# One layer of polar attention and butterfly feed-forward: bounds first on VectorE, rstd on ScalarE behind the third logarithm, feed-forward steps in halves in other slots

## The edit

- Prologue: VectorE takes the bounds of units 2 to 4 earlier (bound 2 before softplus 1, bound 4 before the maximum of the scales). ScalarE takes exponentials and logarithms in turn, the root of units 0 and 1 comes behind the logarithm of unit 3, and the exponentials of the scales behind the last logarithm. TensorE takes mean square 0 before amplitudes 2 to 4, mean squares 2 to 4 and all values before spread 1; unit 3's phases go to another bank.
- GpSimd makes the whole up direction (low, then middle stages) before the down direction, and signals each.
- `up_turn`, `down_mid` and `down_lo` are each split in two halves; all feed-forward steps get other slots, and VectorE takes the up steps and the high up stages between the splits of the units instead of behind them. The values are copied out ahead of `normalise(1)`, and `normalise` of units 2, 3 and 4 is done ahead of unit 2's turn.
- Tail: the bias matmul of `y` 1 is done ahead of `x1_turn` 1, and 10 and 5 warming matmuls become 5 and 4.

```diff
-SPREAD_AT = ((("spread", 2), 0), (("spread", 3), 1), (("spread", 4), 7))
-
-STEPS = ((("up_lo", 0), 19), (("up_lo", 1), 20), (("up_mid", 0), 21), (("up_mid", 1), 22), (("up_turn",), 28), (("o_turn", 0), 32),
-         (("down_mid",), 34), (("attn_turn", 0), 35), (("wo", 0), 36), (("down_lo",), 37), (("x1_turn", 0), 40))
+STEPS = ((("spread", 2), 0), (("spread", 3), 1), (("spread", 4), 5), (("up_lo", 0), 7), (("up_lo", 1), 8), (("up_mid", 0), 12), (("up_mid", 1), 13),
+         (("up_turn", 0), 24), (("up_turn", 1), 25), (("down_mid", 0), 27), (("down_mid", 1), 28), (("down_lo", 0), 30), (("down_lo", 1), 31), (("o_turn", 0), 34),
+         (("attn_turn", 0), 35), (("wo", 0), 36), (("x1_turn", 0), 39))
...
-    spreads = [("spread", u) for u in range(2, NU)]
     end_order = [("o_turn", 1), ("attn_turn", 1), ("wo", 1), ("y", 0), ("x1_turn", 1)]
-    misc_order = spreads + [s for s, n in STEPS] + end_order
+    misc_order = [s for s, n in STEPS] + end_order
+    early = [s for s, n in STEPS if s[0] in ("spread", "up_lo", "up_mid")]
     misc = {s: (i % 2, i // 2) for i, s in enumerate(misc_order)}
 
...
-    place_at = dict(SPREAD_AT)
-    place_at.update(STEPS)
+    place_at = dict(STEPS)
...
-            return (ps_m[:, 0, :], ps_m[:, 1, :], ps_o[:, 0, :], ps_s[:, 3, :], ps_o[:, 1, :])[u]
+            return (ps_m[:, 0, :], ps_m[:, 1, :], ps_o[:, 0, :], ps_s[:, 0, :], ps_o[:, 1, :])[u]
...
                     full(s, ins)
                 elif k in ("down_mid", "down_lo"):
                     if k == "down_mid":
-                        pe.wait_ge(mid_ready, 1)
+                        pe.wait_ge(mid_ready, 2)
                         pe.wait_ge(down_hi_done, 2)
                     else:
-                        taken(("down_mid",))
+                        pe.wait_ge(lo_ready, 2)
+                        taken(("down_mid", s[1]))
                     m = fill(s)
                     wide = mid_wide if k == "down_mid" else lo_wide
-                    for b in range(HB):
-                        ins = by_strips(m[:, b * D:(b + 1) * D], wide[:, 1, b, :], down_feat[:, b, :])
+                    for i in (0, 1):
+                        b = 2 * s[1] + i
+                        ins = by_strips(m[:, i * D:(i + 1) * D], wide[:, 1, b, :], down_feat[:, b, :])
                     full(s, ins)
                 elif k == "up_turn":
                     pe.wait_ge(up_hi_done, 2)
                     m = fill(s)
-                    for b in range(HB):
-                        ins = by_strips(m[:, b * P:(b + 1) * P], up_feat[:, b, 0:D], ident[:, :])
+                    for i in (0, 1):
+                        ins = by_strips(m[:, i * P:(i + 1) * P], up_feat[:, 2 * s[1] + i, 0:D], ident[:, :])
                     full(s, ins)
                 elif k == "o_turn":
                     t = s[1]
...
-                    taken(("down_lo",))
+                    taken(("down_lo", 1))
                     taken(("x1_turn", s[1]))
                     pe.wait_ge(tail_loaded, 16 * 3)
                     pe.wait_ge(consts_ready, 2)
-                    m = fill(s) if s[1] == 0 else y_bank(1)
-                    pe.matmul(m[:, 0:D], bias_ones[:, :], out_bias_sb[:, :], start=True, stop=False)
+                    m = y_bank(s[1])
+                    if s[1] == 0:
+                        fill(s)
+                        pe.matmul(m[:, 0:D], bias_ones[:, :], out_bias_sb[:, :], start=True, stop=False)
                     pe.matmul(m[:, 0:D], x1T[:, s[1] * P:(s[1] + 1) * P], ident[:, :], start=False, stop=False)
                     for b in range(HB):
...
             def scores(sl):
                 if sl.n == 0:
                     pe.wait_ge(edge_ready, 1)
-                    pe.wait_ge(msq_log, 1)
+                    pe.wait_ge(tanh_done, 4)
                     pe.wait_ge(normed, 1)
                     keep_warm(ps_s[:, 0, :], WARM)
                     pe.wait_ge(first_placed, 16 * 2 * len(PRODUCTS))
...
                 step(("attn_turn", 1))
                 step(("wo", 1))
                 step(("y", 0))
-                keep_warm(ps_o[:, 0, :], 10)
+                keep_warm(ps_o[:, 0, :], 5)
+                pe.matmul(y_bank(1)[:, 0:D], bias_ones[:, :], out_bias_sb[:, :], start=True, stop=False)
                 step(("x1_turn", 1))
-                keep_warm(ps_o[:, 0, :], 5)
+                keep_warm(ps_o[:, 0, :], 4)
                 taken(("x1_turn", 1))
                 for b in range(HB):
                     pe.matmul(hidden_bank(1, b), up_w[:, b * P:(b + 1) * P], x1T[:, P:NQ], start=True, stop=True).then_inc(hid_made, 1)
...
             amplitudes(1)
             pe.wait_ge(phi_w_loaded, 16)
             phases(0)
+            pe.wait_ge(heads_ready, 1)
+            mean_squares(0)
             amplitudes(2)
             amplitudes(3)
             amplitudes(4)
-            pe.wait_ge(heads_ready, 1)
-            pe.wait_ge(amp_sum, 1)
-            mean_squares(0)
             mean_squares(1)
             phases(1)
             pe.wait_ge(strips_ready, 1)
+            phases(2)
             pe.wait_ge(amp_sum, 2)
             spread(spread_bank(0), 0).then_inc(spread_made, 1)
-            phases(2)
-            pe.wait_ge(amp_sum, 4)
             phases(3)
             pe.wait_ge(amp_sum, NU)
             phases(4)
-            pe.wait_ge(flag_ready, 1)
-            flag = pe.value_load(shifted[0:1, 0:1])
+            for u in range(2, NU):
+                mean_squares(u)
             pe.wait_ge(v_w_loaded, 16)
             make_values(3)
             pe.wait_ge(tanh_done, 1)
             make_values(0)
             make_values(4)
-            pe.wait_ge(tanh_done, 4)
-            for u in range(2, NU):
-                mean_squares(u)
+            pe.wait_ge(tanh_done, 2)
             make_values(1)
+            pe.wait_ge(tanh_done, 3)
+            make_values(2)
             pe.wait_ge(tanh_done, 5)
             spread(spread_bank(1), 1).then_inc(spread_made, 1)
-            make_values(2)
+            pe.wait_ge(flag_ready, 1)
+            flag = pe.value_load(shifted[0:1, 0:1])
             with pe.If(flag < 1):
                 attention(after)
                 finish()
             with pe.If(flag > 0):
-                for s in spreads:
+                for s in early:
                     step(s)
                 row_maxima()
-                attention({n: [s for s in after[n] if s not in spreads] for n in after})
+                attention({n: [s for s in after[n] if s not in early] for n in after})
                 finish()
 
         @block.scalar
...
             soft_exp(0)
             soft_exp(1)
             soft_log(0)
+            soft_exp(2)
             soft_log(1)
-            soft_exp(2)
+            soft_exp(3)
             soft_log(2)
-            soft_exp(3)
             soft_exp(4)
+            soft_log(3)
+            rms_of(0)
+            soft_log(4)
             act.wait_ge(scales_split, 1)
             act.activation(q_scale[:, :], q_scale[:, :], ACT.Exp)
-            act.activation(head_scale[:, :], head_scale[:, :], ACT.Exp).then_inc(q_scale_exp, 1)
-            act.wait_ge(flag_ready, 1)
-            flag = act.value_load(shifted[0:1, 0:1])
-            rms_of(0)
-            soft_log(3)
-            soft_log(4)
+            act.activation(head_scale[:, :], head_scale[:, :], ACT.Exp).then_inc(scales_exp, 1)
             act.preload_act_table_set(TABLE_SIN_TANH)
             for u in range(NU):
                 tanh(u)
                 sines(u)
             act.preload_act_table_set(TABLE_EXP_LN)
             rms_of(1)
+            act.wait_ge(flag_ready, 1)
+            flag = act.value_load(shifted[0:1, 0:1])
             with act.If(flag < 1):
                 exps(False)
                 gelus()
...
@@ -759,8 +760,6 @@
             link(pool.tensor_scalar(under[:, :], over[:, :], 0.0, None, ALU.is_equal))
             pool.tensor_tensor(q_scale[:, :], q_scale[:, :], under[:, :], ALU.mult).then_inc(scales_split, 1)
 
-            pool.memset(v_ext[:, :, :, HD:VW], 1.0).then_inc(ones_ready, 1)
-
             def square(u):
                 pool.wait_ge(amp_sum, u + 1)
                 pool.tensor_tensor(soft[:, UNITS[u]], amp[:, UNITS[u]], amp[:, UNITS[u]], ALU.mult).then_inc(squared_late, 1)
@@ -784,32 +783,27 @@
             def widen(f, ready, d):
                 for b in range(HB):
                     ins = f(d, b)
-                if d:
-                    ins.then_inc(ready, 1)
-                else:
-                    link(ins)
-
-            pool.wait_ge(q_scale_exp, 1)
+                ins.then_inc(ready, 1)
+
+            square(2)
+            pool.wait_ge(scales_exp, 1)
             pool.tensor_scalar(head_scale[:, :], head_scale[:, :], DOWN, None, ALU.mult)
             pool.tensor_scalar(q_scale[:, :], q_scale[:, :], Q_UP / math.sqrt(HD), None, ALU.mult).then_inc(scales_ready, 1)
-            square(2)
+            square(3)
+            square(4)
```

(88 more changed lines are left out.)

## The program it belongs to

```python
def attention(x, Wq_amp, Wk_amp, Wq_phi, Wk_phi, Wv, Wo, score_log_scale):   # x: (1, 2048, 128), 16 heads of 8
    q_amp, k_amp = (split_heads(softplus(x @ W.T)) for W in (Wq_amp, Wk_amp))
    q_phi, k_phi = (split_heads(pi * tanh(x @ W.T)) for W in (Wq_phi, Wk_phi))
    q_amp = q_amp / sqrt(mean(q_amp ** 2, -1) + 1e-6)
    k_amp = k_amp / sqrt(mean(k_amp ** 2, -1) + 1e-6)
    scores = (q_amp cos(q_phi) . k_amp cos(k_phi) + q_amp sin(q_phi) . k_amp sin(k_phi)) / sqrt(8)
    scores = where(causal, scores * exp(score_log_scale)[head], -inf)
    return (softmax(scores) @ v) @ Wo.T

def ffn(x, W_exp, b_exp, up_weights, up_bias, down_weights, W_con, b_con, down_bias):   # hidden width 512
    h = butterfly(x @ W_exp + b_exp, up_weights)       # 9 stages, stage i mixes indices 2**i apart
    h = gelu(h + up_bias)
    return butterfly(h, down_weights) @ W_con + b_con + down_bias

x = layernorm(x + attention(x, ...))
x = layernorm(x + ffn(x, ...))
```

## Baseline

| | us |
|---|---|
| median of 3 runs | 106.1 (105.92 to 106.45) |
| profiled execution | 106.77 |
| its span, slowest core | 105.2 (cores 100.0 to 105.2) |
| TensorE matmul busy | 82.7 (79%) |
| VectorE busy | 60.0 (57%) |
| ScalarE busy | 56.7 (54%) |
| GpSimd busy | 41.7 (40%) |

### Its profile

How to read it: one execution, slowest core, us unless ns; L and a number is a source line. 1 busy time by engine, 2 the same in 40 slices (tenths; PEclk the granted TensorE clock), 3 DMA queues, 4 the chain that set the end, 5 groups by cost and what they waited for, 6 DMA issues and landing times.

```text
span 105.2 us, 4164 instructions; the slowest of 8 cores (100.0 to 105.2 us)
## 1 busy us (share of the span) xinstructions
PE 82.7 (79%) x1621; PEld 57.5 (55%) x1621; DVE 60.0 (57%) x126; ACT 56.7 (54%) x85; POOL 41.7 (40%) x90
## 2 busy tenths in 40 slices
PE   2799773953999999899989999907999777899700
PEld 2365223642997666565555565506678546577500
DVE  5673955999169999999113793881223312333220
ACT  0414458999933698599945794900526392211300
POOL 4993058988779988879400000000000100020220
PEclk9999999999589999999999999985589999999975
DMA  1989506004430174746441000000000000000101
GB/s 13 235 196 247 181 10 220 7 3 106 102 104 0 22 202 106 207 123 167 118 106 27 6 6 0 6 0 6 0 0 6 6 3 6 0 6 0 33 11 31
DMA packets 7229, 6.91 MB, mean 66 GB/s; under 512 B 1314, under 2 KB 6308, under 8 KB 7204
## 3 DMA queue, kind: packets, MB, share of 16 engines
q1 hardware_dynamic: 6628, 6.32, 22.8%
q10 hardware_dynamic: 576, 0.27, 1.2%
HBM read 2.91 MB, written 0.13 MB: 29 GB/s over the span
## 4 chain that ended last, share of the span: by engine, by line
PE 47%; DVE 17%; issue 12%; DMA 7%; ACT 7%; SPq 3%; POOL 1%; POOLq 1%; DVEq 1%; ACTq 0%
PE ps_o L530 13%; PE ps_m L369 10%; PE ps_s L504 7%; DMA w_sb<-w_in 4%; PE ps_s L362 4%; DMA kq_words<-parts 4%; DVE hi_a L947 3%; DVE hi_b L947 3%; SPq L330 2%; ACT phase L656 2%; PE ps_m L398 2%; ACT phase L662 2%; PE ps_o L394 2%; DVE v_ext L931 2%; PE ps_o L388 1%
## 5 line engine op out<-in xcount | busy, mean ns | idle before, releaser
L687 ACT ACTIVATE prob<-ps_s 128x960 f32<-128x960 f32 (+11 forms) x42 | 34.4, 863 | 21.8 <-PE ps_s L509 21.5
L530 PE MATMUL ps_o<-prob,v_ext 128*9 128x128 f32 (+7 forms) x768 | 24.7, 248 | 1.2 <-issue 1.2
L836 POOL TENSOR_TENSOR rstd<-lnv,minus_half 128x1 f32<-128x1 f32 x4 | 2.2, 554 | 47.8 <-DVE lnv L986 47.8
L504 PE MATMUL ps_s<-kq_words 64*128 64x256 f16 (+15 forms) x256 | 15.3, 227 | 0.8 <-DMA kq_words<-parts 0.6
L530 PEld LDWEIGHTS ps_o<-prob,v_ext 128*9 128x9 f32 x768 | 12.9, 91 | 5.0 <-issue 1.3
L504 PEld LDWEIGHTS ps_s<-kq_words 64*128 64x128 f16 x256 | 6.8, 96 | 9.5 <-issue 9.2
L509 PE MATMUL ps_s<-one_hot,mask_keys 64*128 64x32 bf16 (+5 forms) x84 | 8.0, 186 | 0.7 <-issue 0.7
L362 PE MATMUL ps_s<-xT_sb,w_sb 128*128 128x512 f32 (+1 forms) x12 | 6.8, 700 | 0.7 <-DMA w_sb<-w_in 0.7
L699 ACT ACTIVATE hidT<-ps_s,up_bias_sb 128x128 f32<-128x128 f32 x8 | 2.3, 368 | 8.4 <-PE ps_s L581 4.6
L369 PE MATMUL ps_m<-ident,o_sb 128*32 128x128 f32 x64 | 3.0, 346 | 4.1 <-DVE o_sb L995 4.1
L1066 DVE COPY up_feat<-ps_m 128x258 f32<-128x258 f32 x4 | 1.7, 427 | 6.7 <-PE ps_m L369 6.7
(11 more groups left out here) (150 smaller groups left out, 167.2 us busy)
## 6 DMA issues: line engine op xcount, KB each, us to landing
kq_words<-parts SPq DMA_DIRECT2D x18, 128.0 KB, 2.5
xT_sb<-xT SPq DMA_DIRECT2D x4, 256.0 KB, 6.3
kq_words<-first_parts SPq DMA_DIRECT2D x6, 128.0 KB, 2.7
lo_sb<-lo_coef SPq DMA_DIRECT2D x1, 512.0 KB, 7.5
kq_words<-parts SPq DMA_DIRECT2D x6, 64.0 KB, 2.8
up_feat<-up_x SPq DMA_DIRECT2D x1, 258.0 KB, 3.2
w_sb<-w_in ACTq DMA_DIRECT2D x2, 128.0 KB, 4.9
down_feat<-down_x SPq DMA_DIRECT2D x1, 256.0 KB, 2.8
```

What stands on the lines that cost most here:

```text
L504: pe.matmul(ps_s[:, 2 * s + b, i * w:(i + 1) * w], kq[rows, sl.first + i, keys], kq[rows, sl.first + i, EDGE * kt:NQ], start=(i == 0), sto ...
L530: ins = pe.matmul(ps_o[32 * j:32 * j + VW, t, blk * P + lo - t * P:(blk + 1) * P], v_ext[:, sl.kt, h, :], prob[:, sl.n % NPROB, h % 2, col ...
L687: ins = act.activation(prob[:, sl.n % NPROB, :, 0:n], ps_s[:, 2 * s:2 * s + 2, 0:n], ACT.Exp, scale=DOWN)
```

## Forecast, written ahead of the run

Behind its first scores the kernel was taken to be bound by TensorE: when scores begin, how long TensorE then stands still, and the tail. 106.1 - 0.8 + 0.2 - 0.6 = 104.9 us, range 103.4 to 106.4.

## Timing with the edit

Slower: a run takes 2.1% more time than it did.

| | before | after |
|---|---|---|
| median of 4 runs, us | 106.01 (105.36 to 106.45) | 108.01 (107.68 to 108.67) |
| ratio to before | 1 | 1.0206, 95% interval 1.0116 to 1.0296 |
| span of the slowest core in the profile, us | 105.2 | 106.1 |
| median core in the profile, us | 101.7 | 105.0 |

The change made the kernel slower by 2.0 us, beyond its interval, where 104.9 us and a gain were forecast.

The account below looks back on a forecast made before the run.

Parts of the forecast that it names:

- The beginning: Prologue up to the first scores: they were to start earlier, gaining 1.2 us or 0.2 at half clock, taken as 0.8.
- This half: Prologue up to ScalarE's table load: mean square 0 ahead of amplitudes 2 to 4 puts the load at 19.7 instead of 18.14.
- The second half: Fifth tanh to first scores: spread 1 loses its wait behind mean squares and values 1, starting at about 28.3 us.
- The way to slower that the prediction did name: Table load to scores: the whole 1.6 us of the later load reaches the scores, giving 107.1 us; slower had chance 0.16.
- The middle: TensorE's wait for VectorE's down stages: one wait ends, another of about 3.4 us remains, 0.2 us worse, no gain.
- What was left of the stall: TensorE's wait for the down stages, which follow the up turn's copies on VectorE: about 3.4 us, with the same clock fall.
- The tail: End of the kernel: the 0.41 us bias matmul leaves the chain and six warming matmuls fewer, 0.6 us gained.
- the sum: Whole kernel: 106.1 - 0.8 + 0.2 - 0.6 = 104.9 us.

## Review

### Why the prediction was wrong

The main cause of the measured loss of 2.0 us is the place of mean square 0 in TensorE's stream. With it put back behind amplitudes 2 to 4 and nothing else altered, the changed kernel took 105.89 us instead of 108.01, a ratio of 1.0028 to the kernel before (interval 0.9977 to 1.0078). A second cause, VectorE's branch around the unused row maxima, kept the kernel from getting faster: with it left out as well the kernel took 104.05 us, 0.9882 of before (0.9786 to 0.9977).

1. *The beginning: the scores were to start 0.8 us earlier. They started 2.2 us later on the median core, 1.95 between the slowest cores.* This is the step that failed with the wrong sign. It had two halves. In the first, the prediction saw that mean square 0, put ahead of amplitudes 2 to 4, makes TensorE wait for VectorE, and put ScalarE's table load ahead of the tanh 1.6 us later; the median core shows 1.6. This half came out, but only as a net: the rest of the new order gained 0.7 us up to there, and the placing cost 3.1 (the table load came 13.0 us behind the first exponential, and 9.9 with the mean square put back). TensorE waited 1.84 us on the slowest core, and amplitudes 2 and 3 behind the wait took 3.35 us at a granted clock of 0.64, against 1.88 us in the kernel before and again with the mean square put back; exponential 2 came at 14.69 us instead of 11.08.

   The second half failed: `spread` 1, which starts right behind the fifth tanh, was to give back all of this delay and 0.2 to 1.2 us more, so that the scores would start 12.3 us behind the table load. They started 14.0 to 14.1 us behind it on five cores and 12.6 on three. TensorE idled 2.0 us for that tanh on all cores; on the slowest the clock was 0.62 from 31.0 to 34.8 us, and the warming matmuls took 3.68 us, where before they took 2.35. The gain was also read from an unlucky core: in the kernel before this stretch took 14.65 us on the slowest core but 13.1 on six of the eight, so there was less to win than it seemed. Even with the mean square put back the scores started only about 0.4 us earlier than before (31.06 against 31.44 us on the median core), not 0.8. The way to slower that the prediction did name, that the 1.6 us reach the scores, is what happened, and more.

   The order matters because an engine works through its stream in order. A short matmul that depends on VectorE (0.43 us) held 1.88 us of amplitudes that depended on nothing more than the input, and with them every exponential behind.

2. *The middle: a stall of 3.4 us was to remain. It was 6.3 us.* The mechanism was right: the stall moved from the turn of the sums to the down step, since the high down stages follow the copies of the up turn on VectorE. Its size missed the branch. The prediction puts it at nothing, without a word. The new order puts it between the high up stages and these copies; on all eight cores VectorE stood 2.8 to 3.15 us behind it. In the kernel before, the same branch lay in a 3.7 us wait for TensorE and cost the slowest core nothing. Moved behind the high up stages in the kernel before, with nothing else changed on VectorE, it raised the median time from 105.84 to 107.91 us; the runs spread from 106.18 to 108.43, so the size is 1 to 2 us, but TensorE's wait behind it grew from 3.3 or 3.4 to 5.4 to 5.8 us on every core. Taking it out of the changed kernel gave 1.8 us when the mean square was also back, and 0.9 us, not told apart from zero, when it was not (the median core gained 1.5 us there). Why less in the second case is only read from the trace: on three cores, the slowest among them, the half turns of the up direction took 1.08 instead of 0.64 us, so that VectorE waited for them where the branch had been.

   The prediction's own figure for the rest of this step has a slip: a stall of 3.4 instead of 3.10 us is 0.3 us worse, not 0.2. It decides nothing.

   The Trainium skill, "Runtime: NRT & Kernel Launch", section "Instruction fetch mechanics", says that a taken branch to a target outside the instructions held near the engine makes it fetch the target before it goes on. The trace agrees: nothing that it shows is awaited, the gap vanishes with the branch, and on all eight cores a packet of 8 KB of one instruction queue starts 1.0 to 1.3 us behind the branch's record, wherever the branch stands, and none starts there in the kernels without it (10 packets of that queue in the whole kernel with the branch, 8 without). The packet takes 0.3 to 1.1 us; what fills the rest of the gap, no run here shows. The Trainium skill, "Advanced Engine Details and Errata", section "Control Flow Timing", gives about 108 ns for a compare-and-branch; the branch's own record is 0.07 us, and the 2.78 us behind it are what counted here.

3. *What was left of the stall, 3.4 us with the same fall of the clock.* With the mean square back and the branch gone it was 3.6 to 4.2 us: right within 0.8. Its reason is shown too. With both causes undone and VectorE's high down stages set ahead of its copies of the up turn, the kernel took 100.31 us instead of 104.05.

4. *The tail: 0.6 us gained.* From the copy of query tile 1's sums to the end of the last layer norm the median core took 12.81 us instead of 13.46, 0.65 less. This step held; how the 0.65 divide between the bias matmul and the fewer warming matmuls was not measured.

That the kernel without either cause ran in 104.05 us, near the 104.9 of the forecast, does not confirm the sum: the forecast had counted the mean square's delay in and had it repaid. It failed on two terms that the change itself brought in: a delay that it had given back further down, where nothing gave it back, and a branch that it did not see come onto the path. What stays open is how the 3.1 us at the table load become 2.1 at the end, and why TensorE's clock was full behind the same wait on some cores and not on others in the same program.

### What to carry to other kernels

Before an instruction that waits for another engine is moved up in a stream, add up what independent work stands behind it: a 0.43 us matmul ahead of the amplitudes cost 2.1 us of the kernel's time. Read a stretch on all cores before a gain is taken from it: on the slowest core the way from the table load to the scores was 14.65 us, on six others 13.1. A branch around a block that isn't taken is not free; read where it stands, and leave it in a stretch where its engine waits anyway, because a reordering that closes the wait also uncovers the branch. When a stall is to be removed, ask which engine's order it hangs on: moving the steps to other slots left it, and moving the down stages ahead of two copies on VectorE took 3.7 us off.

### What the runs showed of the hardware

Going round a block that isn't entered cost VectorE 2.78 to 3.15 us behind a branch record of 0.07 us, on all eight cores, and about 0.6 us more for the read of the flag ahead of it (0.54 us). One packet of 8 KB of an instruction queue starts in each of these gaps, 1.0 to 1.3 us behind the branch. In the time of the whole kernel the branch was worth 0.9 to 2.1 us when it stood on the path.

TensorE's waits of 1.84 and 2.05 us in the prologue of the slowest core were each followed by a stretch at a granted clock of 0.64 and 0.62 (the 1.2 GHz level for part of it), in which the next matmuls took up to nearly twice as long: 3.35 against 1.88 us. The wait alone does not decide it. Behind the first wait two of eight cores, which had waited 2.08 and 2.33 us, kept the full speed (1.98 us), and behind the second, 2.0 us on all, three did (2.34 us for the warming matmuls, against 3.09 to 3.68).
